# Four-layer graph network: layer-norm normalisation as scalar_tensor_tensor with a broadcast rstd

### What does this kernel compute?

```python
x = _L0_gnn_ref(x, adj, ...)   # y = x + h_prime
x = _L1_gnn_ref(x, adj, ...)   # y = x + out @ Wo + bo
x = _L2_gnn_ref(x, adj, ...)   # y = h + x
x = _L3_gnn_ref(adj, adj, x, ...)
# the end of L0, L1 and L2:
mu = jnp.mean(y, axis=-1, keepdims=True)
var = jnp.mean(jnp.square(y - mu), axis=-1, keepdims=True)
return (y - mu) * jax.lax.rsqrt(var + EPS) * gamma + beta
```

### What does the change do?

The two instructions of `nrm` take another form. Before, `tensor_scalar` read `y` and two per-partition scalars, the mean and `rstd`. After, `scalar_tensor_tensor` reads `y`, the mean as per-partition scalar, and `rstd` as a second tensor operand: one element a partition, repeated along the 256 columns with step 0. The arithmetic, the order of the steps and the semaphores stay as they are.

```diff
                 if step == "nrm":
                     dve.wait_ge(*finished(it, "gpsimd", "pow", part))
                     for g in range(G):
-                        a = nc.vector.tensor_scalar(p.y[:, g, :], p.y[:, g, :], p.mv[:, g, 0:1], p.rstd[:, g:g + 1],
-                                                    ALU.subtract, ALU.mult)
+                        a = nc.vector.scalar_tensor_tensor(p.y[:, g, :], p.y[:, g, :], p.mv[:, g, 0:1],
+                                                           p.rstd[:, g:g + 1].to_broadcast([P, D]), ALU.subtract, ALU.mult)
                     a.then_inc(mine, 1)
```

### What did one profiled run look like?

How to read it: one execution, slowest core, us unless ns; L and a number is a source line. 1 busy time by engine, 2 the same in 40 slices (tenths; PEclk the granted TensorE clock), 3 DMA queues, 4 the chain that set the end, 5 groups by cost and what they waited for, 6 DMA issues and landing times.

```text
span 242.2 us, 5654 instructions; the slowest of 8 cores (238.1 to 242.2 us)
## 1 busy us (share of the span) xinstructions
PE 216.5 (89%) x2182; PEld 191.7 (79%) x2182; DVE 189.3 (78%) x448; ACT 163.4 (67%) x526; POOL 77.4 (32%) x82
## 2 busy tenths in 40 slices
PE   7692988999889799999799898999999999999960
PEld 7592778977567688899699797778979999999960
DVE  1325689799989869778798899999958467799885
ACT  3335379999979564868599898998762844542630
POOL 1020213530761663535438247463400100002011
PEclk9799897999999999999999999999999999999996
DMA  5999995000000000000000000000000000000111
GB/s 93 289 226 251 279 318 200 0 3 3 0 4 3 0 3 3 0 5 0 0 3 1 3 0 3 0 5 0 0 3 0 3 0 0 3 1 24 55 53 43
DMA packets 8346, 11.38 MB, mean 47 GB/s; under 512 B 768, under 2 KB 6912, under 8 KB 7808
## 3 DMA queue, kind: packets, MB, share of 16 engines
q1 hardware_dynamic: 8320, 11.03, 16.0%
HBM read 9.98 MB, written 1.05 MB: 46 GB/s over the span
## 4 chain that ended last, share of the span: by engine, by line
PE 49%; DVE 19%; ACT 12%; SPq 7%; DMA 6%; issue 3%; POOL 3%; POOLq 0%; ACTq 0%
PE bank_A L333 12%; PE bank_B L333 8%; DMA w_in<-in_weights 6%; ACT E L600 6%; DVE y L841 4%; PE bank_A L526 4%; PE bank_A L344 4%; PE bank_B L526 4%; PE bank_A L356 3%; SPq L291 2%; DVE nmax L798 2%; PE bank_B L344 2%; DVE bank_A L795 2%; POOL E L716 2%; PE bank_B L381 2%
## 5 line engine op out<-in xcount | busy, mean ns | idle before, releaser
L716 POOL TENSOR_TENSOR E<-E,rsum 128x512 f32<-128x512 f32 x32 | 36.1, 1136 | 55.6 <-DVE rsum L802 55.5
L600 ACT ACTIVATE E<-bank_B,nmax 128x128 f32<-128x128 f32 x64 | 23.9, 459 | 0.9 <-DVE nmax L798 0.9
L600 ACT ACTIVATE E<-bank_A,nmax 128x128 f32<-128x128 f32 x64 | 23.6, 436 | 0.9 <-DVE nmax L798 0.9
L333 PE MATMUL bank_A<-xT_hi,w_hi 128*128 128x256 f32 x64 | 18.9, 314 | 2.2 <-DVE w_lo L759 2.2
L367 PE MATMUL bank_A<-kT,qT 32*128 32x128 f32 x128 | 19.8, 287 | 0.4 <-ACT E L600 0.4
L724 POOL TENSOR_TENSOR rstd<-var,minus_half 128x2 f32<-128x2 f32 x12 | 8.9, 743 | 34.8 <-DVE var L837 34.7
L367 PE MATMUL bank_B<-kT,qT 32*128 32x128 f32 x128 | 19.8, 287 | 0.0
L727 POOL TENSOR_TENSOR rstd<-var,minus_half 128x1 f32<-128x1 f32 x8 | 4.5, 564 | 46.7 <-DVE var L956 46.7
L367 PEld LDWEIGHTS bank_A<-kT,qT 32*128 32x128 f32 x128 | 15.8, 186 | 4.0 <-issue 2.4
L841 DVE TENSOR_SCALAR y<-y,mv,rstd 128x256 f32<-128x256 f32 x24 | 15.7, 695 | 3.7 <-POOL rstd L724 3.7
L333 PE MATMUL bank_A<-xT_hi,w_lo 128*128 128x256 f32 x64 | 18.1, 301 | 0.0
(11 more groups left out here) (201 smaller groups left out, 777.7 us busy)
## 6 DMA issues: line engine op xcount, KB each, us to landing
w_in<-in_weights SPq DMA_DIRECT2D x3, 1024.0 KB, 14.1
xT<-in_xt SPq DMA_DIRECT2D x8, 128.0 KB, 6.7
row<-in_rows SPq DMA_DIRECT2D x1, 1024.0 KB, 9.6
l_in<-in_l_weights SPq DMA_DIRECT2D x2, 512.0 KB, 10.5
xn<-in_x SPq DMA_DIRECT2D x4, 256.0 KB, 12.3
out<-xn SPq DMA_DIRECT2D x8, 128.0 KB, 1.8
w_in<-in_weights SPq DMA_DIRECT2D x3, 256.0 KB, 6.4
absent<-in_adj SPq DMA_DIRECT2D x4, 128.0 KB, 10.7
```

The source lines that it names most:

```text
L333: mm = nc.tensor.matmul(bank[:, oc * GN:(oc + 1) * GN], a, b, start=first and i == 0 and (last or oc == 0), stop=last and i == len(terms) ...
L600: a = nc.scalar.activation(p.E[:, part].rearrange("p g c n -> p (g c) n")[:, k], p.AB[part % 2][:, k * P:(k + 1) * P], ACT.Exp, bias=p.nma ...
L716: nc.gpsimd.tensor_tensor(e, e, p.rsum[:, part].unsqueeze(2).to_broadcast([P, SB, P]), ALU.mult).then_inc(mine, 1)
```

### How fast was the old version?

| | before |
|---|---|
| time, median of 3 runs | 245.64 us (244.05 to 255.33) |
| span of the profiled execution, slowest core | 242.2 us |
| spans of the 8 cores | 238.1 to 242.2 us |
| TensorE (PE) busy | 216.5 us, 89% |
| VectorE (DVE) busy | 189.3 us, 78% |
| ScalarE (ACT) busy | 163.4 us, 67% |
| GpSimd (POOL) busy | 77.4 us, 32% |
| mean granted TensorE clock | 0.971 (core 5, the slowest) |
| share of the chain that ended last, by engine | PE 49%, DVE 19%, ACT 12%, SP queue 7%, DMA 6%, POOL 3% |
| of that, the changed line (L841) | 4% of the span |
| who waited for L841 | TensorE's transposes L356, weight load: 6.4 us in 6 times |

### What happened to the run time?

Change in run time: +0.8%.

| | before | after |
|---|---|---|
| ratio of times, 95% interval | 1 | 1.008, 1.0051 to 1.0109 |
| time, median without the executions at about 254 us | 244.8 us (10 executions) | 246.7 us (7 executions) |
| span of the profiled execution, slowest core | 242.2 us | 244.8 us |
| spans of the 8 cores | 238.1 to 242.2 us | 237.4 to 244.8 us |
| VectorE busy | 189.3 us | 191.4 us |

The kernel became slower by 0.8%, about 2.0 us of 245. A part of the executions of either kernel (5 of 15 before, 8 of 15 after) ran with the clock of one die lowered for long, at 253 to 256 us; the medians and ratios leave those out.

The account below looks back on a forecast made before the run. The prediction took the kernel to be bound by TensorE, busy 216.5 of 242.2 us, with VectorE on the chain between layers. It added 0.3 us of VectorE's 2.8 to 245.64, giving 245.9 us, range 243.3 to 247.8.

Parts of the forecast that it names:

- the waits behind GpSimd would stay: In the changed VectorE line: reading two SBUF tensors, the new form still collides with GpSimd, repeated second tensor or not.
- The 5.8 us of waiting inside the old instruction: The 24 old instructions take 15.7 us, 9.9 at the median; the other 5.8 are waits, expected not to be won.
- an instruction alone would be 0.07 us longer: For each of the 24 VectorE instructions, up to 0.07 us more when undisturbed, 1.7 us of VectorE in all.
- an instruction that had waited would leave the wait 0.14 us later: Behind GpSimd, the new instruction has perhaps 0.28 us left against about 0.14; for about eight instructions, 1.1 us.
- VectorE would be busy for up to 2.8 us more: On VectorE: 1.7 us from longer instructions and 1.1 us from later exits out of waits, 2.8 us together.
- 0.3 us of it would reach the end: About half the instructions lie on the chain and TensorE has other pairs' work queued, so 0.3 of 2.8 us counts.

### Why was the prediction right on the instructions and wrong on how much reaches the end?

The forecast was 245.9 us, 0.3 us more than before, in a range of 243.3 to 247.8; measured were 2.0 us more, 0.8%, which lies in the range.

The main cause is the length of the new instruction in six of the twelve normalisations, those that run beside GpSimd and that TensorE waits for. On cores at the full clock it made the stretch from the first `rstd` (the result of GpSimd's `pow`) to the end 1.33 us longer (173.52 against 172.19). In a second pair of kernels, the old and the new form each with 14 idle transposes on TensorE in its longest stall, so that the clock fell on no core there, the change still cost a factor of 1.0058, or 1.4 of the 2.0 us (0.7 to 2.2 us by the intervals), and the stretch grew by 1.18 us on the average of the eight cores.

**That the waits behind GpSimd would stay: right.** The forecast read this from another VectorE instruction with two SBUF tensors, which took 1.03 us beside GpSimd and 0.69 alone. After the change the pair of instructions near 134 us ran beside GpSimd's 1.28 us and took 1.89 us, against 0.88 alone; the longest instruction took 1505 ns (1378 before). The 5.8 us of waiting inside the old instruction were not won. A `scalar_tensor_tensor` of the same size with its second tensor in PSUM took 0.42 us inside a GpSimd instruction, and with a constant in place of the mean the new form waited all the same (a pair took 1.82 us, and 0.76 alone), so it is the second tensor in SBUF that waits. The Trainium skill, page "SBUF — State Buffer", section "Who interferes with whom", says that a VectorE instruction with two SBUF inputs contends with a GpSimd instruction that reads SBUF; the trace agrees, with the 1.89 us pair, and shows it for a second input that is one element repeated with step 0.

**That an instruction alone would be 0.07 us longer: right.** The median rose from 412 to 484 ns. With a constant in place of the mean it was 424 ns, so 60 of the 72 ns are the scalar read from memory.

**That an instruction that had waited would leave the wait 0.14 us later: right.** In the pair near 118 us, which waits through two GpSimd instructions, the last one ended 0.28 us behind GpSimd, against 0.14 us, and GpSimd's own instruction between the two took 0.13 us more (1.22 against 1.09). The pair grew from 2.39 to 2.66 us. With a constant in place of the mean the 0.28 us stayed, so they belong to the form.

**That VectorE would be busy for up to 2.8 us more: right.** The changed line took 2.5 us more (15.7 to 18.2), VectorE as a whole 2.1 us.

**That 0.3 us of it would reach the end: wrong, and this is the step that failed.** It was 1.2 to 1.3 us. The forecast spread the 2.8 us over all 24 instructions and let TensorE's other work hide most, with no row for the share. But the profile before had said which count: TensorE waited for this line in six places, and six of the twelve pairs lay on the chain, those near 71, 80, 118, 132, 146 and 161 us. All six run beside GpSimd, and there a pair grows by more than one alone (0.15 us):

| pair near, us | before | after | difference |
|---|---|---|---|
| 71 | 1.37 | 1.58 | 0.21 |
| 80 | 2.39 | 2.65 | 0.26 |
| 118 | 2.39 | 2.66 | 0.27 |
| 132 | 1.68 | 1.89 | 0.21 |
| 146 | 1.53 | 1.74 | 0.21 |
| 161 | 1.93 | 2.19 | 0.26 |
| sum | | | 1.42 |

The first five of them grew by 1.16 us, and the stretches that hold them by 1.17. Of the last one's 0.26 us, 0.05 to 0.16 can be seen at the end. The six other pairs added nothing: five run alone (0.72 to 0.74 us before, 0.87 to 0.88 after), and the sixth, near 96 us, meets GpSimd and grew most of all, from 0.77 to 1.09 us, but TensorE does not wait for it. With the forecast's own sizes, 0.14 us for an instruction that waits and 0.07 us for one that does not, the three pairs that wait once would grow by 0.21 us and the three that wait twice by 0.28: 1.5 us, which gives about 247.1 us.

**What the forecast left out: the clock.** The longest stall of TensorE behind this line grew from 1.68 to 1.95 us, and behind it the granted clock on some cores was 0.50, the lower level of 1.2 GHz, for about 3 us. In the profiles this happened on two of eight cores before and on six after, and cost each 1.1 to 1.5 us in the stretch around it. Filling the stall with 14 idle transposes kept the clock there at 1.00 on all cores and took the time from 1.0080 to 1.0035 of the kernel before; in the old kernel the same filler gave 0.9977. So the filler's gain was 0.0045 with the new form and 0.0023 with the old; the difference, about 0.5 us, is what these ratios leave for the added falls, and it is within the intervals. Fewer falls did not by themselves give time back: with the new form in all pairs but the one at that stall, the stall was 1.68 us again and only two or three cores fell, but the kernel took 1.0077 (1.0053 to 1.0101). The traces show that it matters which core falls. In the two profiles of that kernel one of the fallen cores was one that had started late (first `rstd` at 69.5 us), and it ended last, at 244.3 and 244.4 us, while a core that had started as late and did not fall ended at 242.8 us. Before the change only two early cores fell, and ended at 238.1 and 239.0 us, far from the slowest. So in these profiles a fall lengthened the kernel only where it hit a late core. How often one falls there with either form was not measured, and so the last 0.5 us or so of the 2.0 us are not settled. That the measured time lay in the range owes something to the range's width, as a whole fall on the slowest core (about 1.5 us) was not in the sum.

### What carries over to other kernels?

When some instructions of a line wait for another engine and others do not, their mean says little: list its occurrences, mark those that the chain of waits passes through, and give each its own change. Here the same edit cost time where it made a pair on the chain 0.21 to 0.27 us longer, and nothing where it made one off the chain 0.32 us longer. A second operand from SBUF, be it one repeated element, does not take a VectorE instruction out of GpSimd's way. And where a stall of TensorE grows, look at the granted clock behind it on every core, and at which cores were late already: here a fall on an early core did not lengthen the kernel.

### What did the runs show of the hardware that was not expected?

- `scalar_tensor_tensor` of 128x256 in float32 took 424 ns (median) with a constant scalar and 484 ns with the scalar read from SBUF; `tensor_scalar` with two scalars from SBUF took 412 ns.
- Alone, the two forms differ by 12 to 72 ns. Behind a wait for GpSimd the second instruction of a pair ended 0.14 us after GpSimd's with `tensor_scalar` and 0.28 us after it with `scalar_tensor_tensor`, be its scalar a constant or read from SBUF.
- A `scalar_tensor_tensor` of the same size with one tensor in SBUF and one in PSUM took 0.42 us in the middle of a GpSimd instruction of 1.28 us, as it does alone.
- A TensorE stall of 1.95 us was followed by the lower clock on some cores and not on others, in the same execution of the same program: six of eight after the change, four of eight with the constant scalar, five of six with the new form in that pair alone. A stall of 1.68 us was followed by it on two, two and three of eight. With the stall down to 0.42 or 0.16 us it was on none of sixteen.
